# A four-layer hybrid network: value weights shared by two bands, fp8 transposes, later evictions, and a feed-forward stream that begins at a tenth of the round

## The edit

The value product goes by window row: each slice of the value tile is loaded once a head and multiplied with the bands of both rows of the unit that use it, so the order of the taps and the layout of the bands change. The transposes ahead of the FFN work on an fp8 tile, as a matmul with an fp8 identity. The first product of the Fourier layer takes all 128 tokens and 192 hidden channels at a time, and rows are stored in another order. The scores come back from DRAM in three parts, and the projection groups are 9, 9, 9 and 3 frequencies. `Ring` gives out the bank used longest ago, and the later projections have one fixed bank. The slots of all streams are halved in length, and most evictions stand one or two half slots later. The second stream starts at 0.1 of the round and takes 0.8 of it (before: from 0 to 0.84). The stretches left out of the diff re-time the lists of the other two streams in the same way, add the fp8 identity, and add a wait for the addition before in `down_add`.

```diff
-FGROUPS = ((0, 9), (9, 18), (18, 24), (24, 30))
+FGROUPS = ((0, 9), (9, 18), (18, 27), (27, 30))
...
-UNIT, LAG = 4, 12
-def pipeline(*steps, each=1.0):
+UNIT, LAG = 8, 24
+def pipeline(*steps, each=0.5):
...
 def image_slots():
     yield from pipeline(
         (0, 1, "taps_load", [0]), (1, 1, "taps_load", [1]), (0, 1, "first_residual", [0]),
-        (0, 3, "v", range(8)), (1, 3, "v_out", range(8)),
-        (1, 3, "turn_x", range(7)), (2, 3, "turn_out", range(7)), (24, 1, "qk_zero", [0]),
-        (6, 3, "row_dft", range(7)), (7, 3, "row_dft_out", range(7)),
-        (27, 1, "project", range(6)), (28, 1, "project_high", range(6)), (29, 1, "project_low", range(6)))
+        (0, 6, "v", range(8)), (1, 6, "v_out", range(8)),
+        (2, 6, "turn_x", range(7)), (3, 6, "turn_out", range(7)), (45, 1, "qk_zero", [0]),
+        (10, 6, "row_dft", range(7)), (11, 6, "row_dft_out", range(7)),
+        (49, 2, "project", range(6)), (50, 2, "project_high", range(6)), (51, 2, "project_low", range(6)))
     yield from pipeline(
         (0, 1, "scores", range(NF)), (3, 3, "scores_out", range(CHUNKS)), (4, 3, "scores_store", range(CHUNKS)),
-        (9, 1, "project", range(6, 9)), (10, 1, "project_high", range(6, 9)), (11, 1, "project_low", range(6, 9)),
-        (18, 1, "project", range(9, 12)), (19, 1, "project_high", range(9, 12)), (20, 1, "project_low", range(9, 12)),
-        (19, 1, "scores_return", [0]), (33, 1, "scores_return", [1]), (35, 1, "rest", [0]))
-    each = 2.0
+        (9, 3, "project", range(6, 12)), (10, 3, "project_high", range(6, 12)), (11, 3, "project_low", range(6, 12)),
+        (19, 1, "scores_return", [0]), (27, 1, "scores_return", [1]), (33, 1, "scores_return", [2]), (45, 1, "rest", [0]))
     yield from pipeline(
-        (0, UNIT, "row_idft", range(UNITS)), (1, UNIT, "shift", range(UNITS)), (2, UNIT, "exp", range(UNITS)),
-        (3, UNIT, "sums", range(UNITS)), (4, UNIT, "divide", range(UNITS)), (5, UNIT, "probs_store", range(UNITS)),
-        (8, UNIT, "band_load", range(UNITS)), (LAG, UNIT, "values", range(UNITS)),
+        (0, UNIT, "row_idft", range(UNITS)), (1, UNIT, "shift", range(UNITS)), (3, UNIT, "exp", range(UNITS)),
+        (4, UNIT, "sums", range(UNITS)), (6, UNIT, "divide", range(UNITS)), (8, UNIT, "probs_store", range(UNITS)),
+        (15, UNIT, "band_load", range(UNITS)), (LAG, UNIT, "values", range(UNITS)),
         (LAG + 1, UNIT, "values_out", range(UNITS)),
-        (LAG + UNIT + 2, 2 * UNIT, "proj", range(7)), (LAG + UNIT + 3, 2 * UNIT, "proj_out", range(7)),
-        *next_image_slots(4), each=each)
+        (LAG + UNIT + 3, 2 * UNIT, "proj", range(7)), (LAG + UNIT + 4, 2 * UNIT, "proj_out", range(7)),
+        *next_image_slots(4), each=1.0)
...
                   proj="d")
     for _, slot in image_slots():
         for step, i in slot:
-            if step in engine:
+            if step == "project" and i >= 6:
+                yield engine[step], step, i, 2
+            elif step in engine:
                 yield engine[step], step, i
             elif step == "scores" and i % WCHUNK == 0:
-                yield "a", step, i // WCHUNK
+                yield "a", step, i // WCHUNK, i // WCHUNK % 2
 def first_jobs():
...
     streams = []
     if conv:
-        streams.append((list(image_slots()), 1.0))
+        streams.append((list(image_slots()), 0.0, 1.0))
     if first:
-        streams.append((list(first_slots()), 1.0))
+        streams.append((list(first_slots()), 0.0, 1.0))
     if second:
-        streams.append((list(second_slots()), 0.84 if first else 1.0))
+        streams.append((list(second_slots()), 0.1, 0.8) if first else (list(second_slots()), 0.0, 1.0))
     if not streams:
-        streams.append((list(pipeline(*next_image_slots(0))), 1.0))
+        streams.append((list(pipeline(*next_image_slots(0))), 0.0, 1.0))
     order = []
-    for n, (slots, share) in enumerate(streams):
+    for n, (slots, late, share) in enumerate(streams):
         total, done = sum(cost for cost, _ in slots), 0.0
         for at, (cost, slot) in enumerate(slots):
-            order.append((share * done / total, n, at, slot))
+            order.append((late + share * done / total, n, at, slot))
             done += cost
     for _, _, _, slot in sorted(order, key=lambda entry: entry[:3]):
         yield from slot
...
     def __init__(self, banks, jobs):
-        self.banks, self.places, self.order, counts = banks, {}, [], {"a": 0, "d": 0}
-        for engine, stage, i in jobs:
+        self.banks, self.places, self.order, counts, last = banks, {}, [], {"a": 0, "d": 0}, [None] * len(banks)
+        for engine, stage, i, *fixed in jobs:
             counts[engine] += 1
-            self.places[stage, i] = len(self.order)
-            self.order.append((engine, counts[engine]))
+            at = len(self.order)
+            bank = fixed[0] if fixed else min(range(len(banks)), key=lambda n: -1 if last[n] is None else last[n])
+            self.places[stage, i] = at
+            self.order.append((engine, counts[engine], bank, last[bank]))
+            last[bank] = at
     def bank(self, stage, i):
-        return self.banks[self.places[stage, i] % len(self.banks)]
+        return self.banks[self.order[self.places[stage, i]][2]]
     def engine(self, stage, i):
...
-        BAND = [band.rearrange("p (x e j q) -> p j q e x", x=W, e=2, j=NEAR) for band in BAND_FLAT]
+        BAND = [band.rearrange("p (x e n) -> p n e x", x=W, e=2) for band in BAND_FLAT]
...
-        XF8 = [area(F0 + i * 384, 128, 384).rearrange("p (i c) -> p i c", c=96) for i in range(2)]
+        XF8 = [area(F0 + i * 96, 128, 96).bitcast(F8).rearrange("p (i c) -> p i c", c=96) for i in range(2)]
...
-                        eng.wait_ge(scores_out[i], 16 * ((3 - i) if part == 0 else 5))
-                    f0, f1 = (0, NF // 2) if part == 0 else (NF // 2, NF)
+                        eng.wait_ge(scores_out[i], 16 * (3 - i, 4, 5)[part])
+                    f0, f1 = ((0, 15), (15, 24), (24, NF))[part]
...
-                            j = 1 if other and e == 1 else 0
+                            j = 1 if other and e == 0 else 0
...
                 def row_store(g):
                     eng.wait_ge(f_emptied["a"], head.past("dft_y", 2 * g))
                     eng.wait_ge(f_emptied["d"], head.past("dft_y", 2 * g + 1))
-                    for half in range(2):
+                    for xh in range(2):
                         for ri in range(2):
-                            p = 64 * half + KP * ri
-                            eng.dma_start(scratch[8 * g:8 * g + 8, ri, :, half].rearrange("x k c -> k x c"),
-                                          AY[g % 2][p:p + KP].rearrange("k s (x c) -> k (s x) c", c=96)
+                            p, x0 = 64 * xh + KP * ri, XH * xh + 4 * g
+                            eng.dma_start(scratch[x0:x0 + 4, ri].rearrange("x k h c -> k x (h c)"),
+                                          AY[g % 2][p:p + KP].rearrange("k s (x n) -> k (s x) n", n=192)
                                           ).then_inc(rows_out[g % 2], 16)
                 def column_load(part):
...
                 def values(u):
                     bank = room(image, c_emptied, "values", u)
                     eng.wait_ge(band_in[u % 2], 16 * (u // 2 + 1))
-                    for i in range(PB):
-                        pairs = [j for j in range(NEAR) if 1 <= PB * u + i + j <= 29]
-                        for j in pairs:
-                            for h in range(HEADS):
-                                mm = eng.matmul(bank[32 * h:32 * h + 32, 112 * i:112 * i + 112],
-                                                VT[:, PB * u + i + j - 1, 32 * h:32 * h + 32], BAND[u % 2][:, j, 2 * h + i],
-                                                start=(j == pairs[0]), stop=(j == pairs[-1]))
+                    near = [w for w in (1, 2, 3, 0, 4) if 1 <= PB * u + w <= 29]
+                    for w in near:
+                        i, n = max(0, w - 3), min(PB - 1, w) - max(0, w - 3) + 1
+                        for h in range(HEADS):
+                            at = QCOLS * (NEAR - 1 - w + i) + PB * h + i
+                            mm = eng.matmul(bank[32 * h:32 * h + 32, 112 * i:112 * (i + n)],
+                                            VT[:, PB * u + w - 1, 32 * h:32 * h + 32],
+                                            BAND[u % 2][:, at:at + (n - 1) * (QCOLS + 1) + 1:QCOLS + 1],
+                                            start=(w == near[0]), stop=(w == near[-1]))
                     mm.then_inc(c_full["a"], 1)
                 def proj(c):
...
                 def hidden(g):
                     eng.wait_ge(f_emptied["a"], head.past("xt2", g))
-                    for xh in range(2):
-                        bank = room(head, f_emptied, "hidden", 2 * g + xh)
-                        for i in range(4):
-                            at = 128 * i + 64 * xh
-                            for half in range(2):
```

(87 more changed lines are left out.)

3 lines of the change are left out of this document (2 added, 1 removed).

## What the kernel has to compute

```python
def _gn(v, G=32, eps=1e-5):
    g = v.reshape(B_, G, C_ // G, H_, W_)
    return ((g - mean(g)) / jnp.sqrt(var(g) + eps)).reshape(v.shape)
...
# layer 0: windowed attention with scores from a 7x7 convolution (C=96, 56x56, 3 heads)
qkv = jnp.einsum('oc,bchw->bohw', w_qkv, x) + b_qkv[None, :, None, None]
attn = jax.lax.conv_general_dilated(qk, w_dm, ...) + b_dm[None, :, None, None]   # 49 scores a pixel and head
attn = jax.nn.softmax(attn + bias_table, axis=2)
vw = jnp.stack([v_pad[..., i // WIN:i // WIN + H, i % WIN:i % WIN + W] for i in range(WIN * WIN)], axis=3)
out = jnp.sum(vw * attn[:, :, None], axis=3)       # then a 96x96 projection
...
# layer 1: 3x3 depthwise convolution, its nine taps from a small network on the pooled image
...
# layer 2
h = jax.nn.relu(_bn(jnp.einsum('bnc,hc->bnh', x, w1), ...))
X = jnp.fft.fft(h, axis=1, norm='ortho')
y = jnp.fft.ifft(xr + 1j * xi, axis=1, norm='ortho').real      # xr, xi: relu of X scaled by channel
o = _bn(jnp.einsum('bnh,ch->bnc', y, w2), ...)
...
def _qlinear(x, W, b):                 # q_mul rounds to fp8 (5 exponent bits, 2 of mantissa), q_acc to fp16
    y = q_acc(jnp.einsum('bsk,nk->bsn', q_mul(x), q_mul(W)))
    return q_acc(y + q_mul(b))
h = jax.nn.relu(_qlinear(x, W1, b1)); y = _qlinear(h, W2, b2)
...
# the whole, x is (8, 96, 56, 56)
x = x + _L0_conv_ref(_gn(x), ...)
x = x + _L1_conv_ref(_gn(x), ...)
t = _to_tokens(x)
t = t + _L2_attn_ref(_ln_t(t), ...)
t = t + _L2_ffn_ref(_ln_t(t), ...)
t = t + _L3_attn_ref(_ln_t(t), ...)    # linear attention, no softmax: q (k'v)
t = t + _L3_ffn_ref(_ln_t(t), ...)
```

## The kernel as it stood

| | before |
|---|---|
| time, median of 3 runs (lowest, highest) | 3235.63 us (3219.32, 3241.39) |
| time of the profiled execution | 3233.18 us |
| span of the profile, mean granted clock | 3231.1 us, 0.839 |
| TensorE matmul busy, share of the span | 2339.4 us, 72% |
| TensorE weight load busy | 1795.2 us, 56% |
| VectorE, ScalarE, GpSimd busy | 51%, 45%, 30% |
| DMA, share of 16 engines | 46.6% in the main queue |

### Profiler output for the unedited kernel

The page is one execution under the profiler, slowest core; times in us unless marked ns, Lnnn a source line. Parts: engine busy times, 40 slices in busy tenths (PEclk is TensorE's granted clock), DMA queues, the critical chain, the costliest instruction groups (busy, mean ns, idle before and its releaser), DMA issues. The chain is left out here.

```text
span 3231.1 us, 58103 instructions
## 1 busy us (share of the span) xinstructions
PE 2339.4 (72%) x21612; PEld 1795.2 (56%) x21612; DVE 1657.0 (51%) x4565; ACT 1459.3 (45%) x3111; POOL 975.4 (30%) x1511
## 2 busy tenths in 40 slices
PE   5464576687778786876778786977787777846756
PEld 1053465565656565765656664755665565624634
DVE  7711252557265644637265734656364725564643
ACT  6521113335454354625354454625462545536754
POOL 0000101117231443217221633236221723165243
PEclk9997779798889797878889798978888888967855
DMA  2346636852575257542575257534665166511200
GB/s 102 131 119 146 188 107 155 210 177 63 127 185 163 70 142 149 146 140 78 121 186 170 66 138 164 159 104 119 126 173 175 49 141 166 166 44 30 78 1 16
DMA packets 347429, 402.97 MB, mean 125 GB/s; under 512 B 299614, under 2 KB 312172, under 8 KB 317756
## 3 DMA queue, kind: packets, MB, share of 16 engines
q1 hardware_dynamic: 347132, 399.01, 46.6%
HBM read 323.42 MB, written 75.50 MB: 123 GB/s over the span
## 5 line engine op out<-in xcount | busy, mean ns | idle before, releaser
L897 PE MATMUL bank<-arena 128*32 128x112 f32 x5280 | 363.2, 371 | 183.9 <-DMA arena<-bands 183.9
L877 PE MATMUL bank<-arena 128*98 128x168 f16 x5040 | 446.0, 249 | 61.9 <-issue 46.2
L877 PEld LDWEIGHTS bank<-arena 128*98 128x98 f16 x5040 | 423.1, 132 | 92.7 <-issue 69.3
L776 POOL CAST arena<-arena 128x512 fp8e5<-128x512 f16 x336 | 290.9, 871 | 528.6 <-DVE arena L1655 528.6
L897 PEld LDWEIGHTS bank<-arena 128*32 128x32 f32 x5280 | 276.2, 134 | 275.9 <-issue 235.1
L1209 ACT ACTIVATE arena<-arena,second_ln_shift,second_ln_scale 128x96 f32<-128x96 f32 x672 | 257.2, 456 | 49.2 <-POOL second_ln_shift L764 49.2
L737 POOL TENSOR_TENSOR arena<-arena,inv 112x294 f32<-112x294 f32 x112 | 87.9, 785 | 601.8 <-DVE inv L1522 601.8
L1565 DVE SCALAR_TENSOR_TENSOR arena<-arena,taps 96x3136 f32<-96x3136 f32 x72 | 250.7, 3482 | 0.2
L1168 ACT ACTIVATE arena<-bank 96x224 f32<-96x224 f32 x112 | 39.4, 352 | 463.7 <-PE bank L897 463.7
L1288 ACT ACTIVATE arena<-bank 128x512 f16<-128x512 f32 x336 | 195.5, 592 | 49.1 <-PE bank L1037 48.3
L1037 PE MATMUL bank<-arena,ff_w1q 96*128 96x512 fp8e5 x336 | 147.0, 451 | 82.3 <-ACT arena L1280 37.7
(11 more groups left out here) (196 smaller groups left out, 4845.5 us busy)
## 6 DMA issues: line engine op xcount, KB each, us to landing
arena<-bands SPq DMA_DIRECT2D x112, 1344.0 KB, 6.1
arena<-taps_hat SPq DMA_DIRECT2D x80, 1029.0 KB, 6.9
scratch<-arena SPq DMA_DIRECT2D x224, 96.0 KB, 2.1
arena<-x_in SPq DMA_DIRECT2D x17, 1176.0 KB, 11.0
scores_hat<-arena SPq DMA_DIRECT2D x80, 192.9 KB
arena<-scores_hat SPq DMA_DIRECT2D x64, 241.2 KB, 9.8
arena<-dft_x_in SPq DMA_DIRECT2D x56, 196.0 KB, 4.0
arena<-idft_x_in SPq DMA_DIRECT2D x56, 196.0 KB, 2.6
```

What stands on the lines that cost most here:

```text
L776: eng.tensor_copy(HQ[q % 2][:, m, :], Z16[j % 2], saturate=False).then_inc(up_done, 1)
L877: mm = eng.matmul(bank[0:2 * TAPS, 168 * i:168 * i + 168], WF[n % 2][:, low, i, ky, :], q[g % 2][:, at, :, ky:ky + H], start=(ky == 0 and ...
L897: mm = eng.matmul(bank[32 * h:32 * h + 32, 112 * i:112 * i + 112], VT[:, PB * u + i + j - 1, 32 * h:32 * h + 32], BAND[u % 2][:, j, 2 * h ...
```

## Timing with the edit

Run time went up by 1.5%.

| | before | after |
|---|---|---|
| time, median | 3238.51 us (4 runs) | 3282.98 us (4 runs, 3277.7 to 3292.1) |
| ratio to before | | 1.0154, 95% interval 1.0113 to 1.0196 |
| time of the profiled execution, span | 3233.18 us, 3231.1 us | 3277.7 us, 3275.6 us |
| TensorE busy, VectorE, ScalarE, GpSimd | 72%, 51%, 45%, 30% | 72%, 51%, 45%, 28% |
| mean granted clock | 0.839 | 0.837 |

A forecast was written before the change was run, and what follows sets the result against it. TensorE, busy 278.4 of 360 us, was taken to bound most of a full round. 60% of 33 us, 20 us a round, gave 150 us off 3235.6 us: 3086 us, predicted as 3090 us, range 2990 to 3185 us.

The forecast's parts named there:

- The value product is bound by loading and issue, so 17 us a round fall away.: Value product on TensorE: 137 ns a matmul whatever its columns; 204 instead of 330 matmuls save 17 us a round.
- The hidden product falls by 3 us a round.: Hidden product on TensorE: 28 wide matmuls instead of 112 take it from 12.1 to about 9 us a round.
- The fp8 transposes save 6 us a round.: Transposes ahead of the FFN: fp8 needs one pass, so 10.0 us a round become about 4 us.
- The wait for the returning scores falls from 11.6 to 5 us.: Scores' return in three parts: 6 of 30 frequencies left for the last, so the wait may fall to 5 us.
- 60% of the freed 33 us show, so 150 us in all.: Whole kernel: 60% of 33 us shows, 20 us a round, 150 us over seven rounds and a half.
- The later start of the second stream counts as nothing.: Second stream's later start: frees VectorE and GpSimd during the taps but crowds the rest, counted as nothing.
- The way to the other side that I gave: Round's start: TensorE finds too little work, 25 us lost in six rounds, half the saving hidden, 3260 us; slower 0.05.

## Looking back

### Why the prediction was wrong

I forecast 3090 us (2990 to 3185), a gain of 150 us; the kernel lost 44 us.

**The main cause of the measured outcome: the new places of the first stream's steps in the fixed order.** In the changed kernel, dependent products of that stream stand closer together (the row transform 22 instead of 26 half slots behind the tokens, the inverse transform over x 14 instead of 16 behind the forward one, the last transform 5 instead of 6 behind its transpose). With these products put back as far apart as in the kernel before, the vector steps and loads between them moving along, and every eviction still one half slot behind its product, the changed kernel's ratio to the kernel before went from 1.0154 to 0.9885, that is by 0.0269 x 3235.63 = 87 us. With the stream's whole list taken back to whole slots the ratio was 0.9834. By round, the two profiled executions differ by 34.4 us in the round without image stream (277.7 to 243.3), 10.5 us in the round without second stream (304.9 to 294.4, little more than such a round scatters), and 60 us in the six full rounds (353.3 to 343.3 in the mean). That is 105 us and not 87, as the kernel before was faster too when the later kernel was timed (3221.2 against 3238.5 us).

The trace shows a part of how, in the transform over x of the round without image stream. First the changed kernel. L1001 is `mix` of one group, L991 `dft_x` of the next, L1630 the first VectorE step on its result, L1647 the last one before its own `mix`; the columns are start us, length us, engine, line, operation, and in brackets the idle time before it and what ended it:

```profile
3027.14 0.38 DVE L1647 SCALAR_TENSOR_TENSOR arena<-arena 96x224 f32<-96x224 f32 x1
3027.57 1.06 PE L1001 MATMUL bank<-w2s,arena 96*112 96x96 f32 x4
...
3029.18 2.56 PE L1001 MATMUL bank<-w2s,arena 96*112 96x96 f32 x12
3031.52 2.90 PE L991 MATMUL bank<-arena 112*96 112x112 f32 x16
3031.77 0.49 ACT L1272 ACTIVATE arena<-bank 112x384 f32<-112x384 f32 x1 [3.81 <-PE bank L1001]
...
3034.25 0.45 DVE L1630 SCALAR_TENSOR_TENSOR arena<-bank,nid,arena 96x224 f32<-96x224 f32 x1 [6.21 <-ACT arena L1257]
...
3039.77 0.38 DVE L1647 SCALAR_TENSOR_TENSOR arena<-arena 96x224 f32<-96x224 f32 x1
3040.20 2.79 PE L1001 MATMUL bank<-w2s,arena 96*112 96x96 f32 x16 [0.51 <-DVE arena L1647]
3042.78 3.19 PE L991 MATMUL bank<-arena 112*96 112x112 f32 x16
```

Then the same stage with the products put apart:

```profile
2954.19 1.70 PE L991 MATMUL bank<-arena 112*96 112x112 f32 x16
2954.54 0.38 DVE L1647 SCALAR_TENSOR_TENSOR arena<-arena 96x224 f32<-96x224 f32 x1
2955.73 1.72 PE L1001 MATMUL bank<-w2s,arena 96*112 96x96 f32 x16
...
2957.19 0.45 DVE L1630 SCALAR_TENSOR_TENSOR arena<-bank,nid,arena 96x224 f32<-96x224 f32 x1 [0.52 <-ACT arena L1257]
...
2962.01 0.38 DVE L1647 SCALAR_TENSOR_TENSOR arena<-arena 96x224 f32<-96x224 f32 x1
2963.10 1.74 PE L991 MATMUL bank<-arena 112*96 112x112 f32 x16
2964.67 1.72 PE L1001 MATMUL bank<-w2s,arena 96*112 96x96 f32 x16
```

A period of the list is 10 half slots. `mix` at 10 shares its slot with the next group's `dft_x`, which is listed first; `mix` at 9 goes ahead of it. So in the changed kernel TensorE waits for VectorE to finish group g, multiplies it, and only then starts `dft_x` of group g+1, for which VectorE sat idle 6.21 us. The loop dft_x, linear, relus, mix holds one group at a time: 11.3 us from one L991 to the next, against 8.9 us with `dft_x` first, and 11.2 against 8.1 us in the mean over the stage's eight groups. The kernel before has that order too, L978 being its `dft_x` and L988 its `mix`:

```profile
3018.31 1.70 PE L978 MATMUL bank<-arena 112*96 112x112 f32 x16
...
3019.84 1.72 PE L988 MATMUL bank<-w2s,arena 96*112 96x96 f32 x16
```

The waits of this stage say the same, first changed (86 us), then with products apart (66 us). L1272 is ScalarE's eviction of `mix`, L1257 its eviction of `dft_x`. The columns are us in total, times, longest:

```profile
ACT arena L1272 <- PE bank L1001: 15.9, 7, 4.8
...
DVE arena L1630 <- ACT arena L1257: 30.6, 8, 6.5
```

```profile
ACT arena L1272 <- PE bank L1001: 2.9, 4, 1.1
...
DVE arena L1630 <- ACT arena L1257: 11.3, 7, 3.4
```

**The larger part of it is TensorE's clock.** The same sixteen records of `dft_x` took 2.90 and 3.19 us in the changed kernel and 1.70 and 1.74 us with the products apart. Now the whole stage: changed, with the products apart, and with the stream's whole list back in whole slots. After the length of the stretch stand busy time and records of TensorE, of its weight loads, of VectorE, ScalarE and GpSimd, then the granted clock:

```profile
3019.50:3105.20 85.70, 64.06 (x467) 56.30 (x468) 49.72 (x169) 55.52 (x136) 20.18 (x38) 0.78 0.11 28
```

```profile
2929.00:2995.50 66.50, 51.48 (x467) 45.52 (x468) 49.49 (x169) 54.44 (x136) 20.20 (x38) 0.95 0.15 39
```

```profile
2924.90:3008.50 83.60, 66.86 (x474) 60.19 (x475) 50.96 (x171) 56.50 (x140) 21.03 (x39) 0.73 0.12 33
```

Of the 19.2 us between the first two, 12.6 us are TensorE taking longer over the same 467 records, and 6.6 us are less idle time (21.6 to 15.0 us). The third has the old order, with `dft_x` first, and little waiting for `mix` (ScalarE 3.4 us in all, against 15.9 us), yet it is nearly as long as the first: it was idle less (16.7 us), but its records took 66.9 us, at a clock of 0.73. So the order alone did not make the stage short; where the clock stayed low, the stage stayed long. Over the whole round, first changed, then apart:

```profile
2853.00:3131.00 278.00, 163.05 (x982) 122.69 (x982) 149.42 (x460) 139.20 (x317) 104.10 (x164) 0.68 0.13 34
```

```profile
2779.00:3022.00 243.00, 142.14 (x982) 105.17 (x982) 148.46 (x459) 137.45 (x317) 104.49 (x164) 0.74 0.16 39
```

The same 982 records cost 163.1 us instead of 142.1 us, and in the six full rounds the same 13536 records cost 1648.3 us instead of 1603.5 us. From 3029 to 3046 us the granted clock was 0.70 in the mean, part of the time at 1.2 GHz, and 1.00 (2.4 GHz) in the matching 14 us of the other kernel. It was no chance of one execution: in all four runs the mean granted clock was 0.837 to 0.840 for the changed kernel and 0.850 to 0.853 with the products apart. The Trainium skill, "TensorE: Matmul & The Clock Gate", Part 1, says that half rate is the default and that activity releases it; these rows agree.

Point by point:

- **"The value product is bound by loading and issue, so 17 us a round fall away."** This step failed first. The product now has 204 matmuls a round instead of 330, two records each, and took 45.2 us against 45.1 us. The three heads' records start together, and the next three start 192 ns later for 112 columns before, and 380 ns later for 224 columns after (medians of the starts in the trace). The time goes by columns, and their number did not change. I had divided busy time by the count, 137 ns a matmul, and took the quotient for a cost per instruction. Records of one form before and after:

```profile
L897 PE MATMUL bank<-arena x660: 348/368/396, 1627.4 to 1776.4; 128*32 128x112 f32 x165
```

```profile
L911 PE MATMUL bank<-arena x408: 367/554/599, 1623.8 to 1788.5; 128*32 128x224 f32 x84, 128*32 128x112 f32 x52
```

That the heads run side by side agrees with the Trainium skill, "TensorEngine Tiling (Array Packing)", Key Properties: different tiles can load and multiply in parallel.
- **"The hidden product falls by 3 us a round."** It failed in the same way: 56 records of 192 columns took 13.6 us where 224 of 96 columns, two side by side, took 12.1 us. It is the same number of columns: at 2.4 GHz a pair started every 83 ns before, and a record of twice the width every 163 ns after (medians).
- **"The fp8 transposes save 6 us a round."** Right in kind: 10.0 to 5.9 us, 4.1 us.
- **"The wait for the returning scores falls from 11.6 to 5 us."** Right: 98.3 us became 32.4 us in the whole kernel, 8.2 us a round.
- **"60% of the freed 33 us show, so 150 us in all."** With the lists and the start of before, everything else of the change was worth 0.84% (3198.0 us against 3224.3 us), 26 us. This is where 124 of the 193 us between forecast and result went. Only some 12 us a round were freed (4.1 + 8.2), and 1.5 us of it went to the hidden product. Of eight rounds' 86 us, 26 showed, 30%.
- **"The later start of the second stream counts as nothing."** Alone on the kernel before it was nothing in the whole (ratio 1.0016), though the round without image stream grew from 241.0 to 251.8 us. With the other parts it was not nothing: it cost 1.3% with the slot lists of before and brought 1.2% with the new lists. A part's worth depends here on the order it is merged into. Why the sign turns was not found.
- **The re-timed lists had no term at all in my sum.** That omission turned the sign: put back in one stream alone, as above, the places are worth 87 us. I had described the evictions as standing later. In truth an eviction that stood one whole slot behind its product now mostly stands one half slot behind, so it is nearer; and it was not the evictions that cost: one half slot more for 18 of them made the kernel slower still (ratio 1.0265 against 1.0154).
- **The way to the other side that I gave** (the late start leaves TensorE too little to do at the start of a round, 3260 us) had nearly the time by luck. The reason is wrong: without the late start the changed kernel's ratio was 1.027 instead of 1.0154, 38 us more. The sum does not give its time either: 3235.6 us plus six times 25 us, less half of 150 us, is 3311 us.

What stays open: the six full rounds lost their gain through the same places (353.3 against 343.3 us), but which pair of steps does it there was not found. With the token stage alone in whole slots they took 349.3 us, with the transform over x alone 356.0 us, and neither shortened the whole (ratios 1.0194 and 1.0225 against 1.0154); why two stages that bring nothing one by one bring so much together is not explained. The places of the vector steps between the products were never put back apart from the products, nor was the last stage (transpose to last transform) by itself. The loop above was shown in one stage of one round, and no run moved `mix` alone; the token stage of that round, 71.5 us against 58.0 us, was not followed step by step. Nor is it known why the clock stayed low in the transform over x when the stream's whole list was back in whole slots (83.6 us, against 66.5 us with the products apart), although the whole took the same within the noise (ratios 0.9834 and 0.9885, intervals 0.9795 to 0.9873 and 0.9834 to 0.9937).

### What to carry to other kernels

Where engines run one fixed merged order, a step list is part of the arithmetic's cost: before a place is moved, write out one period of the in-order queue and look whether a product of group g now stands ahead of the product of group g+1 that it used to follow; a move by one place can close a loop over three engines. Ask of a busy time whether it goes by columns or by count, by the starts of neighbouring records, before fewer and wider instructions are counted as a gain. Compare TensorE's busy time for the same records in two kernels before a longer stage is put down to waits: two thirds of the difference was the clock here. When a change bundles several parts, time it with each part taken out: here the list of one stream hid a kernel 1.7% faster than the one before.

### What the runs showed of the hardware

- The value product ran at the same pace at either clock. In the kernel before, 48 records of one unit (three heads side by side, 112 columns) took 3.27 us at 1.2 GHz and 3.31 us at 2.4 GHz, and over the whole kernel three together started every 192 and 191 ns (medians). Sixteen records of `dft_x`, 112 columns one by one, took 3.19 and 1.70 us, and started every 187 and 96 ns. First the values, then `dft_x` (stretch, length, busy time and records of TensorE and of its weight loads, clock, DMA share, GB/s):

```profile
1293.90:1297.20 3.30, 3.27 (x48) 2.84 (x48) 0.50 0.33 59
1040.80:1044.20 3.40, 3.31 (x48) 2.75 (x48) 1.00 0.39 66
```

```profile
3000.50:3003.80 3.30, 3.19 (x16) 2.98 (x16) 0.50 0.45 139
1317.70:1319.50 1.80, 1.70 (x16) 1.57 (x16) 1.00 0.04 9
```

- So three side by side are nearly three for the price of one at 1.2 GHz (192 against 187 ns), and 3 x 96 / 191 = 1.5 at 2.4 GHz. The packing alone does not explain that: the hidden product before, two side by side with 96 columns that lie together in memory, started a pair every 160 and 83 ns, as the lone 96-column records of the token transposes at the head of the Fourier layer did (160 and 82 ns), two for one at either clock. What the values have besides are three tiles instead of two and moving columns that lie 192 bytes apart; no run parts these two.
- In a stage where engines wait for each other, the clock is part of the wait: TensorE's sixteen records of one group took up to 3.19 us instead of 1.74 us. The stage above took 85.7 us with 21.6 us of TensorE idle and a clock of 0.78, and 66.5 us with 15.0 us idle and 0.95.
